# Queries and keys turned in fp32 and split after the turning, with the norms' weights as scalars of rows

## The chip, the cores and the metric

One NeuronCore of a Trainium2 chip runs the whole program. The metric is the time of one execution on the device in microseconds (us); the median of the runs is the kernel's time.

## The reference, cut to what matters

Two blocks follow each other on x of 2 x 2048 tokens and 128 features. Each is a layer norm, an attention and a routed feed-forward whose product is added to x. The change lies in the second block, in what prepares its attention:

```
q, k, v = xn @ wq.T, xn @ wk.T, xn @ wv.T           # 16 heads of 8 features
q = q * rsqrt(mean(q*q over the head) + 1e-6) * q_norm_w
k = k * rsqrt(mean(k*k over the head) + 1e-6) * k_norm_w
# the last 508 tokens of each sequence: (x0, x1) of each pair of features
#   becomes (x0*cos - x1*sin, x0*sin + x1*cos)      # rope
q = q / sqrt(8)
attention = softmax(q @ k.T) @ v
```

The feed-forward of that block sends each token to one of 8 experts: softmax of the logits, the largest, and a gate that is normalised over all tokens.

## The kernel before, in words

The program is a sequence of stages, each a block in which every engine has its own list of instructions and waits on semaphores that are written out by hand. The next block starts when all engines are through the one before. The stage of the change is `route_and_operands` (L891). It lies between the layer norm of the second block and `sorted_experts` (L1202), and the attention follows that. It does two things, and both use the normalised tokens as a transposed matrix `xnT`.

First it routes. VectorE adds the bias to the logits (L1086), takes the softmax with ScalarE's exponential (L1017), finds each token's expert as a one-hot row (L1105), lets PE count them (L1000, L1001), works out each token's slot (L1108 to L1128) and the gates (L1134 to L1141). With the slots POOL scatters the tokens into DRAM (L961), and SP loads them back in sorted order (L954).

Second it makes the attention's operands, for 16 groups of 256 tokens (`NG`, `COLS`). Queries and keys are needed as 128 features by tokens and, for precision, as three bf16 parts (`hi`, `mid`, `lo`) whose sum is the fp32 value. In the kernel before a group goes through these steps:

- `project` (L968, PE): two tiles of 128 tokens by 512 columns, queries and keys without and with the norms' weights (`wqk`, made by VectorE at L1093 and L1095), and by 128 columns of values.
- `square` (L1019) and `take_values` (L1025) on ScalarE, `statistics` (L1146) on VectorE, `take_root` (L1030) on ScalarE, `scale` (L1153) on VectorE: the weighted queries and keys times the root's inverse.
- `rope` (L1160, VectorE) for the last two groups of each sequence, so for groups 6, 7, 14 and 15.
- `first` (L1034, ScalarE: cast to bf16), `remainder` (L1174, VectorE), `second` (L1042, ScalarE), `third` (L1178, VectorE): the three parts.
- `turn` (L979, PE): twelve bf16 transposes of 128 x 128, six for queries and six for keys, when the third part is made and the bank is free.
- `take` (L1046 on ScalarE, L1182 on VectorE): the turned parts go from PSUM to the final buffers `U`. ScalarE takes the queries, and ScalarE and VectorE take the keys in turns.

Each engine has one list, so the order of the steps in the loops sets who stands behind whom: on PE `project(g + 2)` and then `turn(g)` (L1004), on ScalarE the square of g, the second cast of g-2, the values of g, the first cast of g-1, the root of g and the copy of g-3 (L1053), and on VectorE the sums of g, the third part of g-2, the scaling and rope of g, the remainder of g-1 and the copy of g-3 (L1187). `project(g)` waits for the scaling of g-2, whose bank it takes.

In the next block and in the attention `load_rows` (L876) copies heads' rows from `U` by DMA.

## Time and profile before

| | us |
|---|---|
| median of 3 runs | 2090.97 |
| lowest and highest | 2089.95, 2092.24 |
| the profiled execution | 2091.87 |
| its span, first to last instruction | 2090.1 |

Over the span PE is busy 1788.5 us (86%), VectorE (DVE) 1634.7 (78%), ScalarE (ACT) 1470.4 (70%) and POOL 303.9 (15%), and the mean granted clock of PE is 0.93 of full speed. Most of the span is the attention, from 664 us on; the stage of the change lies from 420 to 575 us. PEld is PE's loading of stationary operands, which overlaps its matmuls. A row of a timeline gives the start, the duration, the engine, the line, what is written from what, the size of output and input as partitions x elements, and in brackets how long the engine stood idle before it and who released it.
### The profile page before, as it was taken

The page shows a single profiled execution, that of the slowest core. Times are in us where ns is not written, and L with a number is a line of the kernel's source. Part 1 is how long each engine was busy: PE and PEld are TensorE (multiplying, and loading weights), DVE is VectorE, ACT ScalarE, POOL GpSimd, SP SyncE. Part 2 cuts the span into 40 slices and gives each one's busy share as a digit, 9 for nine tenths or more (in the row PEclk, how much of TensorE's full clock was granted, in tenths as well). Part 3 has the DMA queues.
Part 4 walks back from the last instruction along what each step waited for, and adds up shares of the span by engine and source line. Part 5 has one row for each costly group of instructions (what it writes and reads, how often), then busy time and mean ns, then how long its engine had stood idle before and what let it go on. Part 6 is the DMA issues. An engine that isn't in the chain of part 4 may idle for free. (4 is left out here: it accounts for less than half of the span.)

```text
span 2090.1 us, 42067 instructions
## 1 busy us (share of the span) xinstructions
PE 1788.5 (86%) x16365; PEld 769.2 (37%) x16365; DVE 1634.7 (78%) x2909; ACT 1470.4 (70%) x2809; POOL 303.9 (15%) x604
## 2 busy tenths in 40 slices
PE   4864879555599999999999999999999999999998
PEld 4544643433386233333233333333233333333334
DVE  3742437654455899999999999999999999999992
ACT  2102547323443588888888888888888888888888
POOL 2371027341030000000000000000000000001211
PEclk9887989566688799999999999999999999999999
DMA  7014111302021001001011010010100101001001
GB/s 244 21 53 115 47 46 52 95 30 60 0 30 52 1 2 17 15 4 17 1 17 17 1 17 5 14 17 2 17 8 11 17 1 17 11 7 22 17 11 51
DMA packets 64293, 61.84 MB, mean 30 GB/s; under 512 B 10752, under 2 KB 52736, under 8 KB 64096
## 3 DMA queue, kind: packets, MB, share of 16 engines
q1 hardware_dynamic: 57952, 46.56, 9.7%
q0 software_dynamic: 6144, 12.60, 2.0%
q8 instruction: 130, 2.13, 0.4%
q14 instruction: 67, 0.55, 0.1%
HBM read 23.21 MB, written 22.94 MB: 22 GB/s over the span
## 5 line engine op out<-in xcount | busy, mean ns | idle before, releaser
L1632 DVE TENSOR_REDUCE at_tops<-bank 128x1 f32<-128x512 f32 x2048 | 1263.9, 683 | 68.4 <-PE bank L1480 49.2
L1603 ACT ACTIVATE experts_then_probs<-bank 128x512 f32<-128x512 f32 x2048 | 1109.6, 598 | 139.9 <-PE bank L1497 113.2
L1480 PE MATMUL bank<-keys,queries 64*128 64x512 bf16 x2048 | 681.0, 389 | 23.6 <-DVE at_tops L1632 19.2
L1497 PE MATMUL bank<-queries,keys 64*128 64x512 bf16 x2048 | 650.1, 383 | 56.2 <-ACT experts_then_probs L1603 56.2
L1511 PE MATMUL bank<-experts_then_probs,values 128*32 128x256 f32 x8192 | 655.0, 391 | 12.2 <-ACT at_sumsT L1621 8.7
L1497 PEld LDWEIGHTS bank<-queries,keys 64*128 64x128 bf16 x2048 | 131.2, 93 | 509.9 <-ACT experts_then_probs L1603 362.5
L1511 PEld LDWEIGHTS bank<-experts_then_probs,values 128*32 128x32 f32 x8192 | 161.7, 108 | 326.5 <-ACT experts_then_probs L1603 193.4
L1480 PEld LDWEIGHTS bank<-keys,queries 64*128 64x128 bf16 x2048 | 169.9, 93 | 115.4 <-DVE at_tops L1632 83.8
L1428 POOL CAST at_shift<-at_neg 128x8 bf16<-128x8 f32 x64 | 14.0, 219 | 1238.3 <-DVE at_neg L1640 1238.3
L669 DVE COPY ep_weights<-WB 128x642 f32 x72 | 35.8, 497 | 91.4 <-DVE ep_slots L680 46.6
L1596 ACT ACTIVATE queries<-bank 3x512 bf16<-3x512 bf16 x128 | 75.4, 589 | 34.4 <-PE bank L1490 31.3
L696 ACT ACTIVATE ep_hT<-bank,ep_weights 128x128 f32<-128x128 f32 x144 | 45.1, 365 | 49.0 <-PE bank L638 48.8
L303 POOL DMA_INDIRECT sorted_pairs<-g_rows,pair_slot x64 | 62.4, 974 | 51.9 <-DVE pair_slot L550 32.7
L1555 PE MATMUL bank<-sum_parity,at_sumsT 128*128 128x18 f32 x512 | 68.2, 267 | 0.8 <-ACT at_sumsT L1621 0.8
L638 PE MATMUL bank<-ep_slotsT,ep_weights 128*128 128x128 f32 x288 | 52.0, 305 | 19.4 <-DVE ep_weights L669 19.4
L991 PE MATMUL bank<-identb,ro_parts 128*128 128x128 bf16 x192 | 23.5, 294 | 51.9 <-ACT query_parts L1015 38.8
L1555 PEld LDWEIGHTS bank<-sum_parity,at_sumsT 128*128 128x128 f32 x512 | 61.9, 191 | 15.5 <-issue 15.5
L1023 ACT ACTIVATE ro_rest<-bank 128x512 f32<-128x512 f32 x16 | 9.5, 596 | 81.5 <-PE bank L975 81.5
L974 PE MATMUL bank<-ro_wqk,xnT 128*128 128x512 f32 x64 | 55.9, 972 | 6.9 <-DVE ro_qk L1158 4.3
L1149 DVE TENSOR_REDUCE ro_st<-ro_rest 128x64 f32<-128x512 f32 x16 | 11.0, 685 | 61.7 <-ACT ro_rest L1023 61.7
L1303 DVE COPY ffn_w<-experts_then_probs 128x512 f32 x39 | 23.2, 594 | 40.6 <-PE bank L1269 37.6
L830 DVE RECIPROCAL qg_den<-qg_den 128x512 f32<-128x512 f32 x8 | 26.8, 3353 | 34.5 <-ACT qg_den L799 34.5
(252 smaller groups left out, 1588.2 us busy)
## 6 DMA issues: line engine op xcount, KB each, us to landing
queries<-query_parts SPq DMA_DIRECT2D x192, 32.0 KB
keys<-key_parts SPq DMA_DIRECT2D x192, 32.0 KB
sorted_pairs<-zeros SPq DMA_DIRECT2D x16, 288.0 KB, 3.7
ep_slots<-sorted_pairs SPq DMA_DIRECT2D x6, 768.0 KB, 9.2
made_of_pairs<-ep_slots SPq DMA_DIRECT2D x6, 768.0 KB, 4.1
sorted_tokens<-zeros SPq DMA_DIRECT2D x8, 312.0 KB, 3.4
x<-in_L_attn_x_dram SPq DMA_DIRECT2D x4, 512.0 KB, 6.4
experts_then_probs<-in_L_ffn_W_dram SPq DMA_DIRECT2D x1, 2048.0 KB, 9.8
```

Of the source, the lines that this page charges most:

```text
L303: pool.indirect_dma_start(sorted_dram, bass.IndirectOffsetOnAxis(ap=r0.slot[i][:, t:t + 1], axis=0), rows[:, t, :], None).then_inc(scatter ...
L638: mm = nc.tensor.matmul(bank[:, H_BANK + u, i * P:(i + 1) * P], wt[:, u, i * P:(i + 1) * P], slotsT[:, j // TPC % TR, j % TPC * P:(j % TPC ...
L669: nc.vector.tensor_copy(wt[:, j % R, :], WB[:, bass.ds(at, STRIDE0)]).then_inc(w_ready, 1)
L696: nc.scalar.activation(hT[:, u, i * P:(i + 1) * P], bank[:, H_BANK + u, i * P:(i + 1) * P], ACT.Relu, bias=wt[:, u, B1_AT + i:B1_AT + i + ...
L974: nc.tensor.matmul(bank[:, first_bank(g) + t, :], xnT[:, at:at + P], wqk[:, :], start=True, stop=True)
L1480: nc.tensor.matmul(bank[:, M_BANK + a % R, :], queries[par][rows, at:at + P], keys[par][rows, kb * CHUNK:(kb + 1) * CHUNK], start=True, st ...
L1497: nc.tensor.matmul(bank[:, S_BANK + s % R, :], keys[par][rows, (s // 2) * P:(s // 2 + 1) * P], queries[par][rows, c * CHUNK:(c + 1) * CHUN ...
L1511: mm = nc.tensor.matmul(bank[32 * j:32 * j + 32, O_BANK, at], values[par][:, s // 2, s % 2, :], probs[:, s % PR, at], start=(g == 0 and ha ...
L1555: mm = nc.tensor.matmul(bank[:, T_BANK, 256 + 18 * t:256 + 18 * (t + 1)], sumsT[:, t * P:(t + 1) * P], k.sum_parity[:, :], start=True, sto ...
L1596: nc.scalar.activation(queries[par][rows, c * CHUNK:(c + 1) * CHUNK], bank[rows, T_BANK, 0:CHUNK // 2].bitcast(BF16), ACT.Copy).then_inc(s ...
L1603: nc.scalar.activation(probs[:, s % PR, :], bank[:, S_BANK + s % R, :], ACT.Exp).then_inc(p_ready, 1)
L1632: nc.vector.tensor_reduce(tops[:, m.number % 2, other_half_of(a) * TPC + a // 2 // QC, a // 2 % QC:a // 2 % QC + 1], bank[:, M_BANK + a % ...
```

## The change

Queries and keys are projected without weights only (256 columns), scaled by the root's inverse, roped, and turned in fp32: four transposes a group, into one bank, as soon as they are scaled. The parts are split after that, straight from the bank into `U`, which becomes one buffer for both. There tokens lie along the row and features on partitions, so the norms' weights are one scalar for each partition: `first` multiplies by it in the cast, and `remainder` in one operation with the subtraction, each once for queries and once for keys. For it the weights' rows are turned on PE behind the first two projections, and VectorE copies one column of each before it goes on with the routing. In roped groups the weights have to act ahead of the turning: they are multiplied into the tables of cosines and sines (`factors`, eight products ahead of the loop), so rope has four tables for queries and four for keys. On PE the turning of g stands ahead of the projection of g+2; ScalarE and VectorE have new orders, and there are two rings of buffers instead of three. Declarations and semaphores' names are cut:

```diff
-            eng.dma_start(to[at:at + DK, :], U[i][of, part, b * SEQ:(b + 1) * SEQ]).then_inc(done, 16)
+            eng.dma_start(to[at:at + DK, :], U[of, i, part, b * SEQ:(b + 1) * SEQ]).then_inc(done, 16)
...
-    R = 3
+    R = 2
...
-        wqk = sb("wqk", [P, 2 * QK])
         norm = sb("norm", [P, QK])
+        of_row = sb("of_row", [P, 2])
...
+        factors = sb("factors", [P, 2, 4, TPC, DK // 2])
+        squares = sb("squares", [P, R, TG, QK])
         qk = sb("qk", [P, R, TG, QK])
...
-        parts = sb("parts", [P, R, PARTS, TG, QK], BF16)
-        rot = sb("rot", [P, 4, TG, 2 * HEADS, DK // 2])
+        rest = sb("rest", [P, R, 2, COLS])
+        rot = sb("rot", [P, 4, 2, TG, HEADS, DK // 2])
...
-        weighted = lambda g: bank[:, first_bank(g):first_bank(g) + TG, QK:2 * QK]
+        turned_bank = lambda g: bank[:, T_BANK + g % 2, :].rearrange("p (i t) -> p i t", i=2)
+        of_part = lambda g, part: U[:, :, part, g * COLS:(g + 1) * COLS]
...
-                    nc.tensor.matmul(bank[:, first_bank(g) + t, :], xnT[:, at:at + P], wqk[:, :], start=True, stop=True)
+                    nc.tensor.matmul(bank[:, first_bank(g) + t, 0:QK], xnT[:, at:at + P], w.wqkv[:, 0:QK], start=True, stop=True)
...
             def turn(g):
-
-                pe.wait_ge(lo, g + 1)
...
-                    out = bank[:, T_BANK + i, :].bitcast(BF16)
-                    for part in range(PARTS):
-                        for t in range(TG):
-                            at = (part * TG + t) * P
-                            mm = nc.tensor.transpose(out[:, at:at + P], parts[:, g % R, part, t, i * D:(i + 1) * D], k.identb[:, :])
-                    mm.then_inc(turned, 1)
+                pe.wait_ge(scaled, g + 1)
+                if turns(g):
+                    pe.wait_ge(roped, turned_until(g))
+                if g >= 2:
+                    pe.wait_ge(hi, g - 1)
+                    pe.wait_ge(rest_out, g - 1)
+                for t in range(TG):
+                    for i in range(2):
+                        mm = nc.tensor.transpose(turned_bank(g)[:, i, t * P:(t + 1) * P], qk[:, g % R, t, i * D:(i + 1) * D], k.ident[:, :])
+                mm.then_inc(turned, 1)
...
             pe.wait_ge(logits_read, 1)
-            pe.wait_ge(weights_made, 2)
             project(0)
             project(1)
+            pe.wait_ge(norm_made, 2)
+            for i in range(2):
+                mm = nc.tensor.transpose(bank[:, SUM_BANK, i * P:(i + 1) * P], norm[:, i * D:(i + 1) * D], k.ident[:, :])
+            mm.then_inc(norm_turned, 1)
             pe.wait_ge(hot_ready, 1)
...
+            pe.wait_ge(row_step, 2)
             pe.wait_ge(sum_ready, 1)
             nc.tensor.matmul(bank[:, SUM_BANK, 0:EXPERTS], k.ones[:, :], col[:, :], start=True, stop=True).then_inc(sum_done, 1)
             for g in range(NG):
+                turn(g)
                 if g + 2 < NG:
                     project(g + 2)
-                turn(g)
...
-                    act.wait_ge(lo, g - R + 1)
-                nc.scalar.activation(rest[:, g % R], plain(g), ACT.Square).then_inc(squared, 1)
+                    act.wait_ge(summed, g - R + 1)
+                nc.scalar.activation(squares[:, g % R], plain(g), ACT.Square).then_inc(squared, 1)
...
             def first(g):
-                act.wait_ge(scaled, g + 1)
+                act.wait_ge(turned, g + 1)
                 if turns(g):
-                    act.wait_ge(roped, turned_until(g))
-                if g >= R:
-                    act.wait_ge(turned, 2 * (g - R + 1))
-                copy(parts[:, g % R, 0], qk[:, g % R]).then_inc(hi, 1)
+                    copy(of_part(g, 0), turned_bank(g)).then_inc(hi, 1)
+                else:
+                    act.wait_ge(row_step, 2)
+                    for i in range(2):
+                        ins = nc.scalar.activation(of_part(g, 0)[:, i], turned_bank(g)[:, i], ACT.Copy, scale=of_row[:, i:i + 1])
+                    ins.then_inc(hi, 1)
 
             def second(g):
                 act.wait_ge(rest_out, g + 1)
-                copy(parts[:, g % R, 1], rest[:, g % R]).then_inc(mid, 1)
-
-            def take(g):
...
-            for g in range(NG + 3):
-                if g < NG:
-                    square(g)
-                if 2 <= g < NG + 2:
-                    second(g - 2)
-                if g < NG:
-                    take_values(g)
-                if 1 <= g <= NG:
-                    first(g - 1)
-                if g < NG:
-                    take_root(g)
-                if g >= 3:
-                    take(g - 3)
+                copy(of_part(g, 1), rest[:, g % R]).then_inc(mid, 1)
+
+            square(0)
+            take_values(0)
+            take_root(0)
+            for g in range(NG):
+                if g + 1 < NG:
+                    square(g + 1)
+                first(g)
+                if g + 1 < NG:
+                    take_root(g + 1)
+                second(g)
+                if g + 1 < NG:
+                    take_values(g + 1)
...
-            cp(wqk[:, 0:QK], w.wqkv[:, 0:QK]).then_inc(weights_made, 1)
-            dve.wait_ge(weights_step, 2)
-            tt(wqk[:, QK:2 * QK], w.wqkv[:, 0:QK], norm[:, :], ALU.mult).then_inc(weights_made, 1)
+            dve.wait_ge(norm_turned, 1)
+            for i in range(2):
+                cp(of_row[:, i:i + 1], bank[:, SUM_BANK, i * P:i * P + 1]).then_inc(row_step, 1)
...
+            dve.wait_ge(norm_made, 2)
+            for i in range(2):
+                for odd in range(2):
+                    of = bc(norm[:, i * D + odd:i * D + DK:2].unsqueeze(1), [P, TPC, DK // 2])
+                    for m, f in enumerate((w.cos, w.sin)):
+                        tt(factors[:, i, 2 * odd + m], f[:, :, :], of, ALU.mult).then_inc(row_step, 1)
...
-                tt(by_head(qk[:, g % R]), by_head(weighted(g)), bc(rstd.unsqueeze(3), [P, TG, 2 * HEADS, DK]), ALU.mult).then_inc(scaled, 1)
+                if g >= R:
+                    dve.wait_ge(turned, g - R + 1)
+                tt(by_head(qk[:, g % R]), by_head(plain(g)), bc(rstd.unsqueeze(3), [P, TG, 2 * HEADS, DK]), ALU.mult).then_inc(scaled, 1)
...
+                dve.wait_ge(row_step, 10)
...
                 at = g % ROPED * TG
-                cos, sin = (bc(f[:, at:at + TG, :].unsqueeze(2), [P, TG, 2 * HEADS, DK // 2]) for f in (w.cos, w.sin))
-                for m, (x, f) in enumerate(((x0, cos), (x1, sin), (x0, sin), (x1, cos))):
-                    tt(rot[:, m], x, f, ALU.mult).then_inc(rope_step, 1)
-                steps += 4
+                for i in range(2):
+                    a = by_head(qk[:, g % R, :, i * D:(i + 1) * D])
+                    x0, x1 = a[:, :, :, 0:DK:2], a[:, :, :, 1:DK:2]
+                    cos0, sin0, cos1, sin1 = (bc(factors[:, i, m, at:at + TG, :].unsqueeze(2), [P, TG, HEADS, DK // 2]) for m in range(4))
+                    for m, (x, f) in enumerate(((x0, cos0), (x1, sin1), (x0, sin0), (x1, cos1))):
+                        tt(rot[:, m, i], x, f, ALU.mult).then_inc(rope_step, 1)
+                steps += 8
                 dve.wait_ge(rope_step, steps)
-                tt(x0, rot[:, 0], rot[:, 1], ALU.subtract)
-                tt(x1, rot[:, 2], rot[:, 3], ALU.add).then_inc(roped, 1)
...
+                for i in range(2):
+                    a = by_head(qk[:, g % R, :, i * D:(i + 1) * D])
+                    tt(a[:, :, :, 0:DK:2], rot[:, 0, i], rot[:, 1, i], ALU.subtract)
+                    ins = tt(a[:, :, :, 1:DK:2], rot[:, 2, i], rot[:, 3, i], ALU.add)
+                ins.then_inc(roped, 1)
...
-                tt(rest[:, g % R], qk[:, g % R], parts[:, g % R, 0], ALU.subtract).then_inc(rest_out, 1)
+                if g >= R:
+                    dve.wait_ge(lo, g - R + 1)
+                if turns(g):
+                    tt(rest[:, g % R], turned_bank(g), of_part(g, 0), ALU.subtract).then_inc(rest_out, 1)
+                else:
+                    for i in range(2):
+                        ins = nc.vector.scalar_tensor_tensor(rest[:, g % R, i], turned_bank(g)[:, i], of_row[:, i:i + 1], of_part(g, 0)[:, i],
+                                                             ALU.mult, ALU.subtract)
+                    ins.then_inc(rest_out, 1)
...
-                tt(parts[:, g % R, 2], rest[:, g % R], parts[:, g % R, 1], ALU.subtract).then_inc(lo, 1)
...
-            def take(g):
-                if g % 2 == 0:
-                    dve.wait_ge(turned, 2 * g + 2)
-                    take_parts(cp, g, 1).then_inc(taken_k_dve, 1)
-
-            for g in range(NG + 3):
-                if g < NG:
-                    statistics(g)
-                if 2 <= g < NG + 2:
-                    third(g - 2)
-                if g < NG:
-                    scale(g)
-                    if turns(g):
-                        rope(g)
-                if 1 <= g <= NG:
-                    remainder(g - 1)
-                if g >= 3:
-                    take(g - 3)
+                tt(of_part(g, 2), rest[:, g % R], of_part(g, 1), ALU.subtract).then_inc(lo, 1)
+
+            statistics(0)
+            scale(0)
+            for g in range(NG):
+                if g + 1 < NG:
+                    statistics(g + 1)
+                remainder(g)
+                if g + 1 < NG:
+                    scale(g + 1)
+                    if turns(g + 1):
+                        rope(g + 1)
+                third(g)
...
-        U = [sb(whole, n, [P, PARTS, TOK], BF16) for n in ("query_parts", "key_parts")]
+        U = sb(whole, "operand_parts", [P, 2, PARTS, TOK], BF16)
```

## Rows read from the trace of the kernel before

**Rows 1.** Busy us by stretch: length, PE, PEld, DVE, ACT, POOL, granted clock, DMA.
```profile
400.00:419.90 19.90, 19.19 (x88) 18.42 (x88) 7.03 (x10) 5.96 (x11) 5.69 (x3) 0.50 0.09 26
442.31:574.66 132.35, 76.84 (x304) 45.61 (x304) 65.25 (x129) 49.21 (x102) 28.46 (x29) 0.68 0.12 35
```

**Rows 2.** Waits within 443 to 574.8 us: total us, times, longest us.
```profile
ACT ro_rest L1023 <- PE bank L975: 76.7, 14, 9.2
```

**Rows 3.** Timeline of one group in the loop: start us, us, engine, line, operation.
```profile
473.35 0.60 ACT L1023 ACTIVATE ro_rest<-bank 128x512 f32<-128x512 f32 x1 [4.24 <-PE bank L975]
...
473.98 0.69 DVE L1149 TENSOR_REDUCE ro_st<-ro_rest 128x64 f32<-128x512 f32 x1 [4.37 <-ACT ro_rest L1023]
...
474.63 0.63 ACT L1015 ACTIVATE ro_parts<-ro_qk 128x512 bf16<-128x512 f32 x1
474.70 0.20 DVE L1151 TENSOR_SCALAR ro_st<-ro_st 128x64 f32<-128x64 f32 x1
474.81 0.68 DVE L1180 TENSOR_TENSOR ro_parts<-ro_rest,ro_parts 128x512 bf16<-128x512 f32 x1
...
475.30 0.81 ACT L1015 ACTIVATE query_parts<-bank 128x768 bf16<-128x768 bf16 x1
475.44 0.55 DVE L1156 RECIPROCAL ro_st<-ro_st 128x64 f32<-128x64 f32 x1
...
476.02 0.69 DVE L1158 TENSOR_TENSOR ro_qk<-bank,ro_st 128x512 f32<-128x512 f32 x1
...
476.25 0.80 PE L991 MATMUL bank<-identb,ro_parts 128*128 128x128 bf16 x6 [2.93 <-ACT query_parts L1015]
...
477.23 0.55 DVE L1010 COPY key_parts<-bank 128x768 bf16<-128x768 bf16 x1
...
478.45 2.02 PE L974 MATMUL bank<-ro_wqk,xnT 128*128 128x512 f32 x2
...
480.69 1.86 PE L974 MATMUL bank<-ro_wqk,xnT 128*128 128x512 f32 x2
...
482.81 0.60 ACT L1023 ACTIVATE ro_rest<-bank 128x512 f32<-128x512 f32 x1 [6.70 <-PE bank L975]
```

**Rows 4.** Timeline of PE in the next block: four fp32 transposes, twice.
```profile
583.60 1.06 PE L1247 MATMUL bank<-ident,g_rows 128*128 128x128 f32 x4
...
604.64 0.60 PE L1247 MATMUL bank<-ident,g_rows 128*128 128x128 f32 x4
```

**Rows 5.** Single lines: durations in ns, min/median/max, first and last start us.
```profile
L1015 ACT ACTIVATE attention_values<-bank x16: 375/376/378, 427.5 to 563.2; 128x256 f32<-128x256 f32 x16
...
L805 ACT ACTIVATE g_rows<-g_rows,pair_gate x32: 384/387/424, 313.4 to 381.4; 128x128 f32<-128x128 f32 x32
...
L834 DVE SCALAR_TENSOR_TENSOR qg_outT<-bank,corrections,qg_den x8: 750/751/751, 314.6 to 376.0; 128x512 f32<-128x512 f32 x8
...
L1247 PE MATMUL bank<-ident,g_rows x32: 272/346/446, 575.0 to 627.7; 128*128 128x128 f32 x32
```

**Rows 6.** Timeline ahead of the loop.
```profile
420.19 0.42 DVE L1086 TENSOR_TENSOR ro_probs<-bank,bg 128x256 f32<-128x256 f32 x1
...
422.14 0.42 DVE L1097 TENSOR_REDUCE ro_one<-ro_probs 128x32 f32<-128x256 f32 x1
...
425.27 0.42 DVE L1105 TENSOR_TENSOR ro_hot<-ro_hot,ro_one 128x256 f32<-128x256 f32 x1
...
429.40 0.60 PE L1000 MATMUL bank<-ro_hot,before 128*128 128x256 f32 x2
...
430.47 0.42 DVE L1108 COPY ro_counts<-bank 128x256 f32<-128x256 f32 x1 [4.78 <-PE bank L1001]
...
433.12 0.29 DVE L1112 TENSOR_TENSOR ro_counts<-ro_counts 128x128 f32<-128x128 f32 x1
```

**Rows 7.** Timeline: the loads of the slots, and two operations of the rope.
```profile
480.70 4.33 SPq L954 DMA_DIRECT2D g_rows<-sorted_tokens  x3
...
486.54 0.75 DVE L1168 TENSOR_TENSOR ro_rot<-ro_qk,sin 128x256 f32<-128x256 f32 x2
```

More of the change, by code:

```diff
@@ L929, in route_and_operands @@
                              "slot_ready"))
-        (weights_step, weights_made, projected, squared, summed, stat, rooted, inverted, scaled, v_out, rope_step, roped, hi, rest_out,
-         mid, lo, turned, taken_q, taken_k_act, taken_k_dve) = (
-            sem(n) for n in ("weights_step", "weights_made", "projected", "squared", "summed", "stat", "rooted", "inverted", "scaled",
-                             "v_out", "rope_step", "roped", "hi", "rest_out", "mid", "lo", "turned", "taken_q", "taken_k_act",
-                             "taken_k_dve"))
+        (norm_made, norm_turned, row_step, projected, squared, summed, stat, rooted, inverted, scaled, v_out, rope_step, roped, turned, hi,
+         rest_out, mid, lo) = (
+            sem(n) for n in ("norm_made", "norm_turned", "row_step", "projected", "squared", "summed", "stat", "rooted", "inverted",
+                             "scaled", "v_out", "rope_step", "roped", "turned", "hi", "rest_out", "mid", "lo"))
         scattered = k.whole.enter_context(nc.semaphore("ro_scattered"))
@@ L979, in turn @@
             def turn(g):
-                pe.wait_ge(lo, g + 1)
-                for i in range(2):
-                    if g and i == 0:
-                        pe.wait_ge(taken_q, g)
-                    if g and i == 1:
-                        pe.wait_ge(taken_k_dve if g % 2 else taken_k_act, (g + 1) // 2)
-                    out = bank[:, T_BANK + i, :].bitcast(BF16)
-                    for part in range(PARTS):
-                        for t in range(TG):
-                            at = (part * TG + t) * P
-                            mm = nc.tensor.transpose(out[:, at:at + P], parts[:, g % R, part, t, i * D:(i + 1) * D], k.identb[:, :])
-                    mm.then_inc(turned, 1)
+                pe.wait_ge(scaled, g + 1)
[8 more added lines that the diff above has]
+                mm.then_inc(turned, 1)
             pe.wait_ge(logits_read, 1)
-            pe.wait_ge(weights_made, 2)
             project(0)
             project(1)
+            pe.wait_ge(norm_made, 2)
+            for i in range(2):
+                mm = nc.tensor.transpose(bank[:, SUM_BANK, i * P:(i + 1) * P], norm[:, i * D:(i + 1) * D], k.ident[:, :])
+            mm.then_inc(norm_turned, 1)
             pe.wait_ge(hot_ready, 1)
@@ L1004, in _ @@
             for g in range(NG):
+                turn(g)
                 if g + 2 < NG:
                     project(g + 2)
-                turn(g)
-        def take_parts(copy, g, i):
-            return copy(U[i][:, :, g * COLS:(g + 1) * COLS],
-                        bank[:, T_BANK + i, :].bitcast(BF16)[:, 0:PARTS * COLS].rearrange("p (j t) -> p j t", j=PARTS))
         @block.scalar
@@ L1088, in _ @@
                 ts(norm[:, i * D:(i + 1) * D].rearrange("p (h e) -> p h e", e=DK),
-                   bc(w.norm_w[:, i, :].unsqueeze(1), [P, HEADS, DK]), scale, None, ALU.mult).then_inc(weights_step, 1)
+                   bc(w.norm_w[:, i, :].unsqueeze(1), [P, HEADS, DK]), scale, None, ALU.mult).then_inc(norm_made, 1)
             dve.wait_ge(logits_read, 1)
@@ L1148, in statistics @@
                 total = st[:, g % R, 0]
-                red(total, by_head(rest[:, g % R]), X_AXIS, ALU.add).then_inc(summed, 1)
+                red(total, by_head(squares[:, g % R]), X_AXIS, ALU.add).then_inc(summed, 1)
                 dve.wait_ge(summed, g + 1)
```

8 lines of the change are left out of this document (removed).

## The prediction

> **What bounds the kernel now.** I read the busy times by stretch first. The stretch from 442.31 to 574.66 us is the loop over the 16 groups of the changed function, from its first sum on VectorE to its last copy on ScalarE: 132.35 us in which PE is busy 77, VectorE 65 and ScalarE 49 [rows 1]. No engine is full, so the loop is held by waits, and a stretch that ends in the end of its block hands every microsecond it loses to the rest of the kernel, which the change doesn't touch but for the order of the axes of one buffer. Then the waits of that stretch: ScalarE stood 76.7 us for the projection, in 14 of the 16 groups [rows 2]. The timeline of one group shows why [rows 3]. The square at 473.35 follows the projection; only behind it, in ScalarE's and VectorE's queues, stands the rest of an older group: the third part at 474.81, the copy of the turned queries at 475.30, and only then the turning at 476.25, the copy of the turned keys at 477.23 and, behind that turning in PE's queue, the next projection at 478.45, whose end lets the next square start at 482.81. So projecting (4.4 us) and everything else (5.1 us) alternate instead of overlapping: 9.5 us for this group, 132.35 / 16 = 8.3 on average.
>
> **What the change does to that ring.** Turning group g now needs only the scaled (and roped) queries and keys of g and stands ahead of the projection of g+2, which also needs only that scaling. The splitting into parts comes after the turning and writes the final buffer itself. So no projection waits any more for a split, and the ring per group is: scaling, turning, first cast, remainder, reciprocal, scaling of the next group. The projection and square of g+2 have two groups' time.
>
> **Price of the parts.**
> - Projection: 512+128 columns per tile become 256+128. At the low clock a tile took 480.69 - 478.45 = 2.24 us [rows 3]; 384/640 of that is 1.34, so 2.7 a group, half at the full clock. It is beside the ring, unless the ring is shorter than turning plus projection (about 3.7 at the low clock).
> - Turning: twelve bf16 transposes become four fp32 ones. Four of those take 1.06 us at the low clock and 0.60 at the full one [rows 4]. On the path.
> - Copies of the turned parts (0.81 us and 0.55 us, [rows 3]) go altogether.
> - First cast: one of 512 columns (0.63) becomes, in the twelve unroped groups, two of 256 with a scale per row. A plain one of 512 takes 0.60 and of 256 0.376 [rows 3, 5], so one of 128 would take 0.265; one of 128 with a scale per row took 0.387 [rows 5], 0.12 more, though it also reads another memory. So 0.50 each and, as neighbours on an engine overlap by some 0.1 (the third part at 474.81 starts 0.09 before the end of the operation at 474.70), 0.88 the pair (ends: 0.63 and 1.0).
> - Remainder: one operation of 512 columns (0.68, as the third part) becomes two with a scalar per row. Such a one of 512 columns takes 0.751 against 0.691 for the plain scaling [rows 3, 5], so 0.48 on 256 (0.42 [rows 6], plus 0.06), 0.87 the pair with an overlap of 0.09 (ends 0.68 and 0.96).
> - Ring at the low clock, from the end of a scaling: 0.06 + turning 1.06, 0.03 + casts 0.88, 0.03 + remainder 0.87, reciprocal 0.55 less an overlap of 0.06, 0.03 + scaling 0.69: **4.1 us**. At the full clock the turning ends 0.46 earlier and VectorE's own queue holds: third part 0.61 (0.69 less overlap), sum 0.69 + 0.03, its scaling 0.20 + 0.03, remainder 0.87 - 0.06, then 0.55 + 0.03 + 0.69: **3.65 us**. The granted clock of the loop was 0.68 on average [rows 1], that is, it went between its two levels; here PE works more of the time at the low level and has gaps of some 1.8 us at the high one (3.65 less 0.5 and 1.35). I take 3.9, in between.
> - Rope (4 groups): six operations of 256 columns become twelve of 128. Two of 256 take 0.75 where one takes 0.42, so they start 0.33 apart [rows 6, 7]; one of 128 takes 0.29 [rows 6], 0.13 less, so 0.20 apart: 8 x 0.20 + 0.09 and 4 x 0.20 + 0.09, with two hand-overs 2.65 us, all on the path (ends: 6 x 0.33 + 0.1 = 2.1, which they take now, and 12 x 0.29 = 3.5). Third part and sum of the neighbours move behind it, under the next turning.
> - Loop: first group from its sum to the end of its scaling 476.02 + 0.69 - 473.98 = 2.7 [rows 3]; 15 further groups x 3.9 = 58.5; rope 4 x 2.65 = 10.6; last group behind its scaling, turning 1.1, cast 0.65, remainder 0.7, cast 0.65, third 0.7: 3.9. Sum **75.7** against 132.35: 56.6 less.
> - Ahead of the loop. VectorE no longer makes the weighted weights, but it now waits for the turned norm weights, and the whole routing is queued behind that wait. PE starts when the logits are read (420.19 + 0.42) instead of after the weights, projects two groups (4 x 1.34 = 5.4, low clock), then turns two tiles (0.5): 426.6; two copies of one column, at most the 0.29 that 128 columns take [rows 6], 0.3 with an overlap. So routing goes on at 426.9 instead of 422.14. Now it takes 425.27 + 0.42 - 422.14 = 3.55 us to the one-hot rows [rows 6], so they are there at 430.4, and PE counts them in 1.07 (429.40 to 430.47, [rows 6]) or twice that at the low clock: 431.5 to 432.5 where VectorE went on at 430.47. I take 1.6 later. Most of the wait is thus hidden, since PE kept the counting until its projections were done anyway; without that cover it would cost 4.8. The eight products of norm weights and rope tables are new, 16 elements a partition: at most 8 x 0.29 = 2.3 [rows 6], at least nothing; I take 1.0, nearer the lower end, as 16 elements are an eighth of that row's and no wait lies between. Sum **2.6 us** later (ends 1.1 and 4.4).
> - POOL's scatter to DRAM starts 1.6 later too. It was through when SP began to load the slots at 480.70 [rows 7]; the loop ends near 442.3 + 2.6 + 75.7 = 520.6, so both stay hidden. The loads of the heads' rows, on SP in the next block, read the same 8 rows of 4 KB each from other addresses: nothing.
>
> Net 56.6 - 2.6 = 54.0 us. The profiled execution took 2091.87 us (span 2090.1, 1.8 around it), so 2037.9 by its own time; the median of the runs is 0.9 lower: **2037**.
>
> **Rivals.**
> 1. *The clock stays low throughout the loop.* From 400 to 419.9 us PE was busy 19.2 of 19.9 us with fp32 transposes and matmuls of 8 columns, and the granted clock was 0.50, the lower level [rows 1]. In the loop itself it rose during the projections: the second tile's pair at 480.69 took 1.86 us against 2.02 for the first [rows 3]. Against this rival: the projections are still some 2.7 of each 4 us. Price: 15 x 4.1 instead of 3.9, 3.0 more, and 0.5 in front: 2040.5. The Trainium skill, "TensorE: Matmul & The Clock Gate", Part 4: PE-mode transpose, says that transposes don't count as work for the clock; the rows from 400 to 419.9 agree, as far as 8-column matmuls are no test of it.
> 2. *The upper bounds together.* The ring is made of hand-overs between three engines, and I allowed 0.03 to 0.06 each. If each costs 0.1 more (five of them), the transposes don't overlap (four at 0.45 [rows 5], 1.8 in all: 0.7 more), and rope costs 3.5, the ring is 4.1 + 0.5 + 0.7 = 5.3: 2.7 + 15 x 5.3 + 14 + 4.5 = 101, with 4.4 in front 27 us less than now: 2064. For it: an ideal chain is seldom met. Against: in the rows a square's end and the sum's start lie 0.03 apart [rows 3].
> 3. *Slower: the two-group lookahead collapses.* ScalarE has the square of g+2 behind the second cast and the values of the group before, and PE has the projection of g+2 behind the turning of g. If one of these closed the ring around a whole group, every step would follow the other: projection 2.9, square 0.6, sum and its scaling 0.95, reciprocal 0.6, scaling 0.7, turning 1.1, casts 0.9, remainder 0.9, cast 0.65, third 0.7: 10.0 a group, 160 + 10.6 + 2.6 against 132.35, 41 slower: 2132. It decides from a period of (132.35 - 2.6 - 10.6 - 6.6) / 15 = 7.5 us on. Against it: the projection's only condition is a scaling two groups back, and the square stands ahead of the first cast.
>
> **Chances.** Forecast (period 3.65 to 4.1, changing clock) 0.62; rival 1 0.22; rival 2 and what lies between it and the forecast 0.11; rival 3 0.03; something near a period of 7.5, no change, 0.02. A measurement of this kernel can tell about 0.2% (4 us) from no change. So faster 0.95, same 0.02, slower 0.03. The range: the full clock throughout gives 15 x 3.65, 3.8 less, and 0.5 in front, so 2033; rope and front at their lower ends take 3.7 more, 2029. Upwards rival 1 with front and rope at their upper ends is 2040.5 + 1.3 + 3.4 = 2045, and half of the way to rival 2 is 2055. That leaves out some 0.1 to 0.15.
>
> **What would show it.** In the profile after: the loop some 76 us long instead of 132; ScalarE's wait for the projection no longer the longest; the matmuls of 256 columns beside first cast and remainder of another group; four transposes a group of about 1.06 or 0.60 us; scalings of unroped groups 3.7 to 4.1 us apart, roped ones 6.3 to 6.8; routing some 4.8 us later at its start but 1.6 at the counts; the attention as long as before. It would be wrong if the scalings stand over 5 us apart, or if the shorter loop came out in a longer next block.

## The result, and the profile after

| | before, us | after, us |
|---|---|---|
| median of 4 runs each | 2090.74 | 2035.36 |
| lowest and highest | 2089.95, 2092.24 | 2034.04, 2036.31 |
| span of the profiled execution | 2090.1 | 2033.7 |
| stage's first operation to the loop's first sum | 22.27 | 24.13 |
| loop's first sum to the next block's first copy | 133.39 | 74.78 |
| that copy to the attention's first operation | 88.09 | 88.07 |
| from there to the end | 1426.3 | 1427.7 |

The ratio of the times is 0.9734, with a 95% interval from 0.9717 to 0.9751. The loop is 58.6 us shorter and the part ahead of it 1.9 longer; the stage itself began 1.0 earlier, and the attention took 1.4 more. Neither what lies ahead of the stage nor the attention was changed.

The loop's busy times by stretch in the kernel after (length, PE, PEld, VectorE, ScalarE, POOL, granted clock, DMA), which answer to [rows 1]:

```profile
443.18:516.91 73.73, 34.73 (x176) 29.04 (x176) 65.13 (x157) 36.86 (x90) 27.71 (x29) 0.82 0.21 61
```

VectorE is busy as long as before (65.1 us) in a loop of 73.7 us instead of 132.35: it is 88% full where it was half full. The granted clock rose from 0.68 to 0.82, though PE is busy for less than half of its former time (34.73 us against 76.84).

The waits of the kernel after within the loop (total us, times, longest), which answer to [rows 2]:

```profile
ACT operand_parts L1014 <- PE bank L990: 15.4, 4, 4.4
ACT operand_parts L1014 <- DVE ro_rest L1188: 9.2, 12, 0.8
...
ACT operand_parts L1040 <- PE bank L990: 7.6, 12, 2.0
DVE ro_rest L1188 <- ACT operand_parts L1040: 3.1, 9, 1.3
...
ACT ro_squares L1022 <- PE bank L977: 0.2, 1, 0.2
```

ScalarE's wait for the projection, 76.7 us before, is gone but for 0.2. It now waits for the turning (the first cast, L1040 in the twelve unroped groups and L1014 in the four roped ones) and for the remainder (the second cast, L1014). ScalarE is busy for half of the loop, so it has room for these waits.

The timeline of one group of the kernel after, which answers to [rows 3]:

```profile
456.77 0.69 DVE L1159 TENSOR_TENSOR ro_qk<-bank,ro_st 128x512 f32<-128x512 f32 x1
...
457.38 0.68 DVE L1194 TENSOR_TENSOR operand_parts<-ro_rest,operand_parts 128x512 bf16<-128x512 f32 x1
...
457.52 0.66 PE L990 MATMUL bank<-ident,ro_qk 128*128 128x128 f32 x4 [1.72 <-DVE ro_qk L1159]
...
457.98 0.68 DVE L1148 TENSOR_REDUCE ro_st<-ro_squares 128x64 f32<-128x512 f32 x1
458.01 0.60 PE L976 MATMUL bank<-wqkv,xnT 128*128 128x256 f32 x2
...
458.21 0.84 ACT L1040 ACTIVATE operand_parts<-bank,ro_of_row 128x256 bf16<-128x256 f32 x2 [0.51 <-PE bank L990]
...
458.70 0.31 DVE L1150 TENSOR_SCALAR ro_st<-ro_st 128x64 f32<-128x64 f32 x1
...
459.09 0.88 DVE L1188 SCALAR_TENSOR_TENSOR ro_rest<-bank,ro_of_row,operand_parts 128x256 f32<-128x256 f32 x2
...
459.88 0.54 DVE L1155 RECIPROCAL ro_st<-ro_st 128x64 f32<-128x64 f32 x1
...
460.46 0.69 DVE L1159 TENSOR_TENSOR ro_qk<-bank,ro_st 128x512 f32<-128x512 f32 x1
```

This is the predicted ring. The scaling at 456.77 ends at 457.46; the turning follows at 457.52, the casts at 458.21, the remainder at 459.09, the reciprocal at 459.88 and the next scaling at 460.46: 3.69 us. The projection (458.01) runs beside the casts. VectorE's own list, from the third part at 457.38 over the sum to the remainder, is nearly as long as the trip over PE and ScalarE, but the trip holds the distance: in all twelve unroped groups the remainder starts 0.03 to 0.04 us behind the end of the casts. In seven of them VectorE waits 0.20 us there; in the group shown no wait appears, but the short operation at 458.70 is recorded with 0.31 us where it takes 0.20 in most groups.

### The profile page after: what moved, and what is told of

The parts are those of the page before. It is cut to its first block and busy times, and to the rows that moved or that the text cites. A ratio compares the mean times of both kernels' runs of the same rounds, so it can differ in the third digit from the quotient of the medians.

```text
span 2033.7 us, 41875 instructions
## 1 busy us (share of the span) xinstructions
PE 1744.1 (86%) x16239; PEld 752.4 (37%) x16239; DVE 1635.8 (80%) x2945; ACT 1458.0 (72%) x2797; POOL 303.3 (15%) x604
## 5 line engine op out<-in xcount | busy, mean ns | idle before, releaser
L733 POOL DMA_INDIRECT g_rows<-made_of_pairs,pair_slot x32 | 31.1, 973 | 142.2 <-SPq L714 132.7
L638 PEld LDWEIGHTS bank<-ep_slotsT,ep_weights 128*128 128x128 f32 x288 | 38.3, 194 | 31.3 <-DVE ep_weights L669 29.7
L1665 DVE RECIPROCAL at_inv<-bank 128x8 f32<-128x8 f32 x64 | 13.3, 208 | 45.3 <-PE bank L1562 45.3
L1628 ACT ACTIVATE at_sumsT<-bank 128x512 f32<-128x512 f32 x64 | 38.2, 597 | 15.0 <-PE bank L1518 14.9
```

The lines of the kernel that those rows point to most:

```text
L638: mm = nc.tensor.matmul(bank[:, H_BANK + u, i * P:(i + 1) * P], wt[:, u, i * P:(i + 1) * P], slotsT[:, j // TPC % TR, j % TPC * P:(j % TPC ...
L1628: nc.scalar.activation(sumsT[:, :], bank[:, O_BANK, :], ACT.Copy).then_inc(sums_out, 1)
```

## Experiments

### The order of the queues alone

How much of the gain needs fp32 turning at all? In the kernel before, only the lists of ScalarE and VectorE were put in another order; all operations stay.

```diff
 ScalarE
-                if g < NG:
-                    square(g)
+                if g >= 3:
+                    take(g - 3)
                 if 2 <= g < NG + 2:
                     second(g - 2)
                 if g < NG:
+                    square(g)
                     take_values(g)
...
-                if g >= 3:
-                    take(g - 3)
 VectorE
-                if g < NG:
-                    statistics(g)
+                if g >= 3:
+                    take(g - 3)
                 if 2 <= g < NG + 2:
                     third(g - 2)
                 if g < NG:
+                    statistics(g)
                     scale(g)
...
-                if g >= 3:
-                    take(g - 3)
```

> The kernel before with nothing but two queues' orders changed: on ScalarE the copy of g-3 and the second cast of g-2 ahead of the square of g, on VectorE the copy of g-3 and the third part of g-2 ahead of the sums of g. All its work stays: 512 projected columns, twelve bf16 transposes, the copies out of PSUM. Theory (projecting and splitting took turns; the gain comes from letting them overlap): the ring is now scaling, remainder, second cast, third part, turning, projection, square, root, scaling, over two groups, 9 to 11 us, so about 5 us a group instead of 8.3, a loop of 85 to 105 us, in all 2044 to 2064. Rival (the gain is the work that went: half of the columns, eight transposes, the copies): the loop stays at 130 us and the time within 4 us of 2091.

Measured: 2043.93 us, ratio 0.9772 (0.9756 to 0.9788), at the lower edge of the expected times. Order alone gives the kernel before 2.28%, where the whole change gives 2.66%. The loop takes 85.5 us, and most scalings of unroped groups stand 4.41 apart. The timeline of one group in this kernel:

```profile
491.68 0.68 DVE L1175 TENSOR_TENSOR ro_rest<-ro_qk,ro_parts 128x512 f32<-128x512 f32 x1
...
492.27 0.55 DVE L1010 COPY key_parts<-bank 128x768 bf16<-128x768 bf16 x1
492.39 0.63 ACT L1015 ACTIVATE ro_parts<-ro_rest 128x512 bf16<-128x512 f32 x1 [1.24 <-DVE ro_rest L1175]
...
493.05 0.69 DVE L1179 TENSOR_TENSOR ro_parts<-ro_rest,ro_parts 128x512 bf16<-128x512 f32 x1 [0.23 <-ACT ro_parts L1015]
...
494.61 0.26 ACT L1032 ACTIVATE ro_st<-ro_st 128x64 f32<-128x64 f32 x1 [0.31 <-DVE ro_st L1150]
...
494.89 0.55 DVE L1155 RECIPROCAL ro_st<-ro_st 128x64 f32<-128x64 f32 x1 [0.32 <-ACT ro_st L1032]
...
495.48 0.69 DVE L1157 TENSOR_TENSOR ro_qk<-bank,ro_st 128x512 f32<-128x512 f32 x1
...
497.46 0.69 DVE L1179 TENSOR_TENSOR ro_parts<-ro_rest,ro_parts 128x512 bf16<-128x512 f32 x1 [0.69 <-ACT ro_parts L1015]
```

The ring is VectorE's remainder (491.68), ScalarE's cast (492.39), third part, sum, a wait of 0.32 for ScalarE's root (494.61), reciprocal and scaling. Two trips to ScalarE stand in it. VectorE fills the one for the cast with the copy of the keys in every second group (492.27, then a wait of 0.23) and waits 0.69 in the group after (497.46); it has nothing to put into the one for the root. It waits for a square only once in this loop, so the ring of two groups over turning and projection, which was expected to hold it at about 5 us a group, does not. In the changed kernel VectorE's list puts steps of a neighbouring group in between, and the ring has one trip, over PE and ScalarE, filled with VectorE's other work.

### The projection ahead of the turning

```diff
             for g in range(NG):
-                turn(g)
                 if g + 2 < NG:
                     project(g + 2)
+                turn(g)
```

> The changed kernel with one exchange: PE projects g+2 ahead of turning g, as in the kernel before. Theory (scaling, turning, cast, remainder, reciprocal, scaling is a ring, and PE's order puts the projection into it): each group's turning waits for 1.35 us (full clock) to 2.7 us (low clock) of projection, so the scalings of unroped groups stand 5.0 to 6.4 us apart instead of 3.7, in all 2055 to 2078. Rival (PE has gaps enough, its order is worth nothing; the gain is in the split after the turning): within 4 us of 2035.4.

Measured: 2071.43 us, ratio 0.9901 (0.9884 to 0.9917), within the time expected; scalings stand 6.2 to 6.8 apart, most of them a little over the expected distances. The timeline of one group in this kernel:

```profile
458.57 0.69 DVE L1159 TENSOR_TENSOR ro_qk<-bank,ro_st 128x512 f32<-128x512 f32 x1
...
459.32 1.20 PE L976 MATMUL bank<-wqkv,xnT 128*128 128x256 f32 x2 [3.02 <-DVE ro_qk L1159]
...
462.01 0.98 PE L990 MATMUL bank<-ident,ro_qk 128*128 128x128 f32 x4
...
465.28 0.69 DVE L1159 TENSOR_TENSOR ro_qk<-bank,ro_st 128x512 f32<-128x512 f32 x1
```

The turning (462.01) stands behind the projection of two tiles, and the ring contains them. While VectorE and ScalarE work through the rest, PE is idle for 3.02 us, and in the projections and the turning behind that (459.32 to 462.80) the granted clock is 0.51: the low level lengthens the ring a second time. So in the changed kernel the order on PE is worth 36 us (2071.43 - 2035.36), or 35 by the ratios.

### Twice the columns in the projection

```diff
-                    nc.tensor.matmul(bank[:, first_bank(g) + t, 0:QK], ...)
+                    for half in range(2):
+                        nc.tensor.matmul(bank[:, first_bank(g) + t, half * QK:(half + 1) * QK], ...)
```

> The changed kernel with the saved columns projected again: 512 for queries and keys per tile instead of 256 (the second half is not read). Theory (the columns lie beside the ring): PE needs some 2.7 us a group at the full clock, less than the 3.68 between two scalings; the loop stays at 74 to 76 us, and only ahead of the loop, where the turned norm weights wait for two projections, 2 to 3 us are lost: 2037 to 2041. Rival (the gain is PE's saved work, 2.2 us of low-clock columns a group): 2055 to 2068.

Measured: 2039.12 us (2032.12 to 2040.6), ratio 0.9738 (0.9717 to 0.9758): no difference from the kernel after that this can tell. Most scalings of unroped groups stand 3.68 apart as there. The timeline of this kernel:

```profile
456.44 0.66 PE L992 MATMUL bank<-ident,ro_qk 128*128 128x128 f32 x4 [0.91 <-DVE ro_qk L1161]
...
456.94 1.03 PE L977 MATMUL bank<-wqkv,xnT 128*128 128x256 f32 x4
...
460.12 0.66 PE L992 MATMUL bank<-ident,ro_qk 128*128 128x128 f32 x4 [0.85 <-DVE ro_qk L1161]
...
485.35 0.60 ACT L1024 ACTIVATE ro_squares<-bank 128x512 f32<-128x512 f32 x1 [2.01 <-PE bank L979]
```

PE's idle time in a group falls from 1.72 us to 0.85 or 0.91, and in these groups nothing waits for it. Behind the second roped group something does: the granted clock is 0.50 from 480 to 485 us, the longer projection keeps the square waiting for 2.01 us (485.35), and that one distance is 5.39. The whole loop is 75.75 us long instead of 74.78. So halving the projection gave the loop some 1 us, and that in one place; ahead of the loop it brought the norms' turning forward by 1.7 us (VectorE takes the turned norms 7.21 after the stage's start instead of 5.50).

### Each transpose twice

```diff
-                for t in range(TG):
+                for t in (*range(TG), *range(TG)):
```

> The changed kernel with each of the four fp32 transposes of a group done twice. Theory (the turning is a link of the ring, and the ring and VectorE's own queue are about equally long): four more transposes cost 0.44 us at the full clock, 0.85 at the low one, VectorE has 0.2 us of waiting left in a group, so the distance of scalings grows from 3.68 to 4.1, 5 to 9 us in all: 2040 to 2044. Rival (VectorE's queue alone sets the distance, the turning is hidden): within 1.5 us of 2035.4.

Measured: 2042.34 us, ratio 0.9763 (0.9747 to 0.9779). The scalings stand 4.12 apart, 0.44 more. In the timeline of this kernel the wait moves on by the same amount, to the casts (0.95 where 0.51 was) and from them to the remainder (0.63 where 0.20 was):

```profile
459.22 1.09 PE L990 MATMUL bank<-ident,ro_qk 128*128 128x128 f32 x8 [1.71 <-DVE ro_qk L1159]
...
460.35 0.84 ACT L1040 ACTIVATE operand_parts<-bank,ro_of_row 128x256 bf16<-128x256 f32 x2 [0.95 <-PE bank L990]
...
461.23 0.88 DVE L1188 SCALAR_TENSOR_TENSOR ro_rest<-bank,ro_of_row,operand_parts 128x256 f32<-128x256 f32 x2 [0.63 <-ACT operand_parts L1040]
```

The turning is a link of the ring with its full length: the distance grows by all that was added, as it does where the ring, and not VectorE's list, already sets it.

### The weights back in the projection

Does the third part of the change, the weights as scalars of rows, bring anything? Here PE again projects plain and weighted columns, and everything else is as after: fp32 turning, splitting behind it, the new orders. Each cast and remainder is one operation of 512 columns, rope has the plain tables, and the norms' weights are not turned and not waited for.

```diff
-                    nc.tensor.matmul(bank[:, first_bank(g) + t, 0:QK], ..., w.wqkv[:, 0:QK], ...)
+                    nc.tensor.matmul(bank[:, first_bank(g) + t, :], ..., wqk[:, :], ...)
...
-                    for i in range(2):
-                        ins = nc.scalar.activation(of_part(g, 0)[:, i], turned_bank(g)[:, i], ACT.Copy, scale=of_row[:, i:i + 1])
...
+                copy(of_part(g, 0), turned_bank(g)).then_inc(hi, 1)
...
-                        ins = nc.vector.scalar_tensor_tensor(rest[:, g % R, i], ..., of_row[:, i:i + 1], ...)
...
+                tt(rest[:, g % R], turned_bank(g), of_part(g, 0), ALU.subtract).then_inc(rest_out, 1)
...
-            dve.wait_ge(norm_turned, 1)
...
+            tt(wqk[:, QK:2 * QK], w.wqkv[:, 0:QK], norm[:, :], ALU.mult).then_inc(weights_made, 1)
```

> The changed kernel with one of its parts undone: the norms' weights are back in the projection's columns (512 per tile), so first cast and remainder are one operation each in every group, rope is six operations with the plain tables, and the routing waits for no turned weights. Turning in fp32 and the new orders stay. Theory (the scalars of rows cost more than the columns, which lie beside the ring): 0.31 us less of VectorE's queue in each unroped group (3.37 between scalings instead of 3.68), 0.45 less in a roped one, 0.7 of table products and about 0.9 of the later counts back: some 7 us, 2027 to 2031, the clock's rise included. Rival (256 columns more a tile take PE's gaps away, and the projection becomes the bound): 2035 to 2055.

Measured: **2023.07 us**, ratio 0.9671 (0.9657 to 0.9684): clearly faster than the kernel after, and below the expected 2027 to 2031. The loop takes 66.94 us instead of 74.78; scalings stand 3.25 apart instead of 3.68, roped ones 5.53 instead of 6.48. The timeline of one group in this kernel:

```profile
458.05 0.69 DVE L1143 TENSOR_TENSOR ro_qk<-bank,ro_st 128x512 f32<-128x512 f32 x1
...
458.80 0.66 PE L990 MATMUL bank<-ident,ro_qk 128*128 128x128 f32 x4 [0.43 <-DVE ro_qk L1143]
...
459.49 0.60 ACT L1010 ACTIVATE operand_parts<-bank 128x512 bf16<-128x512 f32 x1 [0.49 <-PE bank L990]
...
459.97 0.20 DVE L1134 TENSOR_SCALAR ro_st<-ro_st 128x64 f32<-128x64 f32 x1
460.12 0.69 DVE L1163 TENSOR_TENSOR ro_rest<-bank,operand_parts 128x512 f32<-128x512 f32 x1
...
460.73 0.54 DVE L1139 RECIPROCAL ro_st<-ro_st 128x64 f32<-128x64 f32 x1
...
461.31 0.69 DVE L1143 TENSOR_TENSOR ro_qk<-bank,ro_st 128x512 f32<-128x512 f32 x1
```

One cast takes 0.60 where two with scales take 0.84, one remainder starts 0.15 behind the short operation ahead of it, and the reciprocal follows it by 0.61 where it takes 0.79 after. Cast and remainder together are 0.42 shorter, which is the difference of the two distances: the expectation had counted VectorE's list alone (0.31), but the cast is a link of the ring too, and in 15 of the 16 groups the remainder starts 0.03 behind it. The 512 columns cost nothing in such a group, since PE still stands idle 0.43 us there (458.80).

### The counting ahead of the projections

The front of that version has no longer the norms' wait, but PE's counting of the one-hot rows stands behind the projections. It is put ahead:

```diff
             pe.wait_ge(logits_read, 1)
+            pe.wait_ge(hot_ready, 1)
...
+            nc.tensor.matmul(bank[:, COUNT_BANK, 0:NW], k.before[:, :], flat, ...)
+            nc.tensor.matmul(bank[:, COUNT_BANK, NW:2 * NW], k.ones[:, :], flat, ...).then_inc(counted, 1)
             pe.wait_ge(weights_made, 2)
             project(0)
             project(1)
```

> The kernel e5_weighted with PE's counting of the one-hot rows ahead of the first two projections instead of behind them. Theory (the whole routing stands behind that counting, and the first projections are not needed before it ends): the one-hot rows are ready some 5.7 us after the stage's start, counting at the low clock takes 2.1, so VectorE goes on 2.5 us earlier: 2 to 3 us less than e5_weighted. Rival (the loop's first groups then find PE late or at the low clock and give it back): within 1 us of e5_weighted.

Measured: 2022.96 us (2021.29 to 2027.24), ratio 0.9673 (0.9659 to 0.9686). The counts are there 7.87 us after the stage's start instead of 10.56 and the loop begins 2.9 earlier, as expected; the total doesn't show it. Five runs that lie 6 us apart can't settle 2.9. Loop and next block are as long as without the exchange, to 0.2 us; from the attention's start to the end this profile has 1428.2, that of the version without it 1426.2. Over the profiles of all ten kernels that stretch, in which nothing was changed but addresses of loads, takes 1426.2 to 1428.3; what moves it is open.

### The norms' wait later in VectorE's list

In the kernel after, the wait for the turned norms and its two copies are put behind the slots, so that the routing no longer queues behind them.

```diff
-            dve.wait_ge(norm_turned, 1)
-            for i in range(2):
-                cp(of_row[:, i:i + 1], bank[:, SUM_BANK, i * P:i * P + 1]).then_inc(row_step, 1)
...
             cp(r.slot[:, :], one[:, :]).then_inc(slot_ready, 1)
+            dve.wait_ge(norm_turned, 1)
+            for i in range(2):
+                cp(of_row[:, i:i + 1], bank[:, SUM_BANK, i * P:i * P + 1]).then_inc(row_step, 1)
```

> The changed kernel with VectorE's wait for the turned norm weights, and its two copies of a column, moved from ahead of the routing to behind the slots. Theory (that wait holds the whole routing for 3.9 us, and PE stands idle 3.8 us before it can count): VectorE goes on with the routing 4 us earlier, PE counts right behind its transposes, and all that follows moves up: 3 to 4.5 us less, 2031 to 2033. Rival, as the prediction had it (most of the wait is hidden, since PE can't count before its projections): 2 us less at most, 2033.4 to 2035.4.

Measured: 2031.94 us, ratio 0.9714 (0.9701 to 0.9727). The front is 19.65 us long instead of 24.13. The ratio's interval overlaps that of the kernel after (0.9717 to 0.9751), so the gain is read from the front and not from the time. The timelines ahead of the loop, first of the kernel after and then of this one:

```profile
424.55 0.23 DVE L1088 COPY ro_of_row<-bank 128x1 f32<-128x1 f32 x2 [3.88 <-PE bank L998]
...
428.28 1.22 PE L1002 MATMUL bank<-ro_hot,before 128*128 128x256 f32 x2 [3.77 <-DVE ro_hot L1098]
...
430.40 0.42 DVE L1101 COPY ro_counts<-bank 128x256 f32<-128x256 f32 x1 [2.17 <-PE bank L1003]
```

```profile
424.60 0.70 PE L1002 MATMUL bank<-ro_hot,before 128*128 128x256 f32 x2 [0.18 <-DVE ro_hot L1095]
...
425.77 0.42 DVE L1098 COPY ro_counts<-bank 128x256 f32<-128x256 f32 x1 [1.22 <-PE bank L1003]
```

After, VectorE stands 3.88 us for the norms' turning (424.55), and so PE, through with its shorter projections, stands 3.77 for the one-hot rows (428.28). Without it PE counts right behind its projections (idle 0.18).

### The mean's factor folded into the root

On the version with counting first, VectorE's short operation between sum and root (0.20 us) goes into the root's scale and bias on ScalarE.

```diff
-                nc.scalar.activation(st[:, g % R, 1], st[:, g % R, 0], ACT.Sqrt).then_inc(rooted, 1)
+                nc.scalar.activation(st[:, g % R, 1], st[:, g % R, 0], ACT.Sqrt, scale=1.0 / DK, bias=eps[:, 0:1]).then_inc(rooted, 1)
...
-                ts(total, total, 1.0 / DK, EPS, ALU.mult, ALU.add).then_inc(stat, 1)
```

> The kernel e6_weighted_count_first with one VectorE operation a group folded into ScalarE: the mean's factor and the epsilon become scale and bias of the square root. Theory (VectorE's own queue sets the distance of scalings, 0.23 us of it is this operation, but without it the turning and the cast hold the ring again): 0.15 to 0.2 us a group less, 2 to 3.5 us less than e6_weighted_count_first. Rival (the ring through turning and cast already sets the distance): within 1 us of it.

Measured: 2022.9 us, ratio 0.9665 (0.9652 to 0.9678), and the scalings still stand 3.25 apart: the expected 2 to 3.5 us did not come, the rival held. The timeline of this kernel, first a row ahead of its loop's first root and then one group:

```profile
439.99 1.28 ACT L1030 ACT_TABLE_LOAD   x1 [8.24 <-DVE ro_st L1135]
...
456.70 0.69 DVE L1144 TENSOR_TENSOR ro_qk<-bank,ro_st 128x512 f32<-128x512 f32 x1
...
458.77 0.69 DVE L1164 TENSOR_TENSOR ro_rest<-bank,operand_parts 128x512 f32<-128x512 f32 x1 [0.18 <-ACT operand_parts L1012]
...
459.96 0.69 DVE L1144 TENSOR_TENSOR ro_qk<-bank,ro_st 128x512 f32<-128x512 f32 x1
```

VectorE now waits 0.18 to 0.20 for the cast in most groups. The saved operation became a wait: turning, cast, remainder, reciprocal and scaling hold this ring, as they did before, and VectorE's list is now shorter. The time alone would be no test of it, since the load of ScalarE's function table (439.99) now falls between the first sum and the first root: the first scaling stands 3.02 behind the first sum instead of 1.81.

## Why the prediction was right

Forecast 2037 us, median 2035.36, inside the range. The loop gained 58.6 us where 56.6 were forecast, and the front lost 1.9 instead of 2.6. Two differences that the forecast didn't have, the stage's start 1.0 earlier and an attention 1.4 longer, nearly cancel, and that is chance. By its steps:

- **The wait that goes.** Predicted: projections no longer wait for a split. Shown: ScalarE's 76.7 us for the projection are down to 0.2, and putting the projection ahead of the turning again costs 36 us. The prediction told this as an effect of turning before splitting. The run with the order alone says more: bf16 turning behind the split reaches 2043.93 with other lists.
- **Period, 3.9 taken between 3.65 and 4.1.** Mis-sized by the choice of clock: the first distance was 4.14, the second 3.95, and from the third on it was 3.68, the ring at the full clock. Fifteen periods were 56.0 us instead of 58.5 (the sum of the measured distances less the ropes). One reading in it was wrong: the prediction let VectorE's list hold at the full clock, with 3.65. By its own terms the ring is longer there, 4.14 - 0.46 = 3.68, and the rows show the ring, with VectorE waiting for the cast. The two lie so close that the forecast didn't suffer. The terms were close: turning 0.66 or 1.11 (0.60 or 1.06), casts 0.84 (0.88), remainders 0.88 (0.87).
- **Rope, 2.65 a group.** Measured 2.76 in the first roped group, from the end of its scaling to the turning, and 6.48 - 3.68 = 2.80 by the distances: 0.5 more in all. That the two agree is chance: the turning behind the first rope took 1.09 us instead of 0.66, at the low clock, and the single cast and remainder of a roped group gave the same back.
- **First and last group, 2.7 and 3.9.** Measured 2.51 and 4.1. The loop, from first sum to last operation, came to 73.73 instead of 75.7.
- **Front, 2.6.** Measured 1.9. The routing went on 5.6 after the stage's start instead of 6.9 (3.5 later than in the kernel before instead of 4.8), since the clock rose during the projections: pairs of 256 columns took 1.19, 1.06, 0.96 and at last 0.60 where I had kept the low clock. The counts came 0.9 later instead of 1.6, the eight products cost 0.68 instead of 1.0, and one operation of the gates took 0.50 where it takes 0.29 or 0.37 elsewhere. "Most of the wait is thus hidden" holds against the kernel before; but the cover, PE's own projections, had shrunk by the same change, and putting the wait elsewhere made the front 4.5 us shorter.
- **Rival 1**, the low clock throughout (2040.5), fell: 0.82 granted. The Trainium skill, "TensorE: Matmul & The Clock Gate", Part 4: PE-mode transpose, says that transposes don't count as work for the clock; here projections of some 1.5 us stood beside 0.66 of transposes in each 3.68, and the full level held, so the loop doesn't test that rule. **Rival 2** needed dearer hand-overs; they were 0.03 to 0.06. **Rival 3** needed a closed lookahead; the run with the projection first closes part of it and reaches 6.2 to 6.8, under the 7.5 from which it would be slower.

What the prediction didn't ask is what each part gives. By the ratios, the order alone gives 2.28% (47.7 us); fp32 turning with the split behind it, together with the lists that VectorE and ScalarE have then, gives another 1.01% (21 us; the loop 18.6 of it), and these two were not run apart; the weights as scalars of rows cost 0.63% (13 us). Between the two profiles' spans lie 12.4 us: the loop has 7.8 and the front 1.7; 1.6 lie in the next block (below) and 1.5 in the attention, where no changed instruction explains them and profiles differ by up to 2.1 anyway. The three versions with weighted columns, 2022.9 to 2023.07, beat both kernels and can't be told from one another.

## What to carry to other kernels

Before a stage's arithmetic is rewritten, follow one group through the engines' lists: an old group's work ahead of a new group's first step closed this ring, and reordering alone gave most of the gain. Ask which engine has idle time before moving a factor: here 256 more columns on PE, which had some, cost nothing in most groups, while a scalar per row split operations on the two engines that set the period. A wait at the head of a long list is hidden only as long as the work that covers it keeps its length.

## What the runs showed of the hardware

Three things I had not expected. The clock after a gap of the same length can differ: in the next block PE stood idle 2.00 us for the same copies in the kernel after and in the one with weighted columns; the eight matmul instructions behind it took 2.06 us in the one (granted clock 0.52 from 535.78 to 539.30) and 1.16 in the other (1.00 from 526.48 to 528.40), and the next eight 1.82 and 1.06. First the kernel after, then the other, timeline of PE:

```profile
535.78 2.06 PE L1265 MATMUL bank<-xnT,ffn_w 128*128 128x128 f32 x8 [2.00 <-DVE ffn_w L1310]
537.64 1.82 PE L1276 MATMUL bank<-ffn_w,ffn_hT 128*128 128x128 f32 x8
```

```profile
526.48 1.16 PE L1238 MATMUL bank<-xnT,ffn_w 128*128 128x128 f32 x8 [2.00 <-DVE ffn_w L1283]
527.47 1.06 PE L1249 MATMUL bank<-ffn_w,ffn_hT 128*128 128x128 f32 x8
```

That is the 1.6 us by which the next block differs between them. In the kernel before, the same gap of 2.00 us was followed by 1.16 us for the first eight and 1.47 for the next, so there the clock fell later. What decides it I didn't try.

Second, VectorE's copies of 128x512 in that block take up to 2.16 us while POOL fills buffers, each ending about 0.28 behind the fill beside it, and 0.41 to 0.43 once POOL is through. ScalarE's operations of 512 columns keep their 0.60 us in the same stretch. The timeline of the kernel after, in which these copies take as long as in the kernel before:

```profile
518.94 2.08 POOL L1294 MEMSET keys<- 128x2048 bf16 x1
...
519.20 2.10 DVE L1311 COPY ffn_w<-experts_then_probs 128x512 f32 x1
...
535.65 0.41 DVE L1311 COPY ffn_w<-experts_then_probs 128x512 f32 x1
```

The copy that began 0.26 behind the fill ends 0.28 behind its end, and eleven copies take 17.7 us (517.96 to 535.65), with PE waiting for some. The Trainium skill, "SBUF — State Buffer", Who interferes with whom, says that a VectorE copy that uses the port shared with GpSimd blocks wholly until a GpSimd operation that began before it is through, and that ScalarE waits for neither; the trace agrees. Filling the buffers at another time wasn't tried.

Third, the two kinds of scalar per row cost unequally: on 256 columns ScalarE's cast takes 0.471 us where the plain copy of [rows 5] takes 0.376, 95 ns more, and VectorE's remainder 0.480 where other operations of 256 columns take 0.42 [rows 6], 60 ns more. The Trainium skill, "ScalarE: Activation LUTs", What ACT_TABLE_LOAD costs, gives 93 ns for each such operand of ScalarE, which the trace bears out.
